# A decoder layer on one core: the next batch's first query and key projections placed in the heads' steps, the first weights split by column group

**Profile.** How to read it: one execution, slowest core, us unless ns; L and a number is a source line. 1 busy time by engine, 2 the same in 40 slices (tenths; PEclk the granted TensorE clock), 3 DMA queues, 4 the chain that set the end, 5 groups by cost and what they waited for, 6 DMA issues and landing times.

```text
span 1445.2 us, 18610 instructions
## 1 busy us (share of the span) xinstructions
PE 1364.3 (94%) x6792; PEld 1112.7 (77%) x6792; DVE 868.0 (60%) x1938; ACT 536.2 (37%) x1185; POOL 182.1 (13%) x200
## 2 busy tenths in 40 slices
PE   6889989988998779999999999999999999999997
PEld 5668867776876668888888888888888888888886
DVE  6676587487577658746547455556554546544555
ACT  2783594396278144323213123213123212212321
POOL 2222132122232125500000000000000000000000
PEclk9999999999999979999999999999999999999999
DMA  7714641860571044300011100010300101210100
GB/s 263 185 49 128 214 111 45 246 162 30 159 234 32 1 153 126 90 27 32 14 59 60 44 0 28 17 59 6 98 1 1 37 18 49 66 37 1 37 8 29
DMA packets 50987, 106.75 MB, mean 74 GB/s; under 512 B 6048, under 2 KB 11936, under 8 KB 49232
## 3 DMA queue, kind: packets, MB, share of 16 engines
q1 hardware_dynamic: 50896, 105.56, 24.3%
HBM read 73.99 MB, written 31.56 MB: 73 GB/s over the span
## 4 chain that ended last, share of the span: by engine, by line
PE 62%; DVE 1%; ACT 0%; DMA 0%; issue 0%; SPq 0%; POOLq 0%; POOL 0%; DVEq 0%
PE ring L1271 24%; PE acc L1342 24%; PE ring L1331 12%; PE ring L1295 1%; PE ring L1318 1%; PE acc L1388 1%; PE acc L1361 0%; DMA stage<-in_Wsu 0%; PE ring L1413 0%; DVE stats L1542 0%; DVE stage L1538 0%; DVE h_lo L1483 0%; DVE g_lo L1502 0%; DVE h L1496 0%; SPq L1127 0%
## 5 line engine op out<-in xcount | busy, mean ns | idle before, releaser
L1244 ACT ACTIVATE ring<-ring,b_sw 128x512 f32<-128x512 f32 x128 | 84.7, 662 | 375.7 <-PE ring L1331 375.7
L1496 DVE TENSOR_TENSOR h<-h,ring 128x512 f32<-128x512 f32 x128 | 87.5, 684 | 207.5 <-ACT ring L1244 207.4
L1271 PE MATMUL ring<-x_parts_hi,w_up_hi 128*128 128x512 f32 x512 | 201.5, 394 | 1.6 <-DVE w_up_lo L1454 1.0
L1271 PE MATMUL ring<-x_parts_lo,w_up_hi 128*128 128x512 f32 x512 | 199.9, 390 | 0.0
L1271 PE MATMUL ring<-x_parts_hi,w_up_lo 128*128 128x512 f32 x512 | 199.8, 390 | 0.0
L1230 ACT ACTIVATE h<-ring,b_up 128x512 f32<-128x512 f32 x128 | 88.2, 689 | 216.1 <-PE ring L1271 198.8
L475 ACT ACTIVATE a_probs<-a_probs,a_ntop 128x512 f32<-128x512 f32 (+3 forms) x256 | 140.5, 552 | 18.5 <-DVE a_ntop L811 17.7
L807 DVE CUSTOM_DVE_ANT_0 a_probs<-a_s,a_dist 128x512 f32<-128x512 f32 (+3 forms) x256 | 110.2, 486 | 45.8 <-PE a_s L662 44.6
L1482 DVE CAST h_hi<-h 128x512 fp32r<-128x512 f32 x128 | 54.4, 425 | 125.8 <-ACT h L1230 125.8
L1271 PEld LDWEIGHTS ring<-x_parts_hi,w_up_hi 128*128 128x128 f32 x512 | 96.5, 188 | 22.4 <-DVE w_up_lo L1454 1.8
L1271 PEld LDWEIGHTS ring<-x_parts_hi,w_up_lo 128*128 128x128 f32 x512 | 96.5, 189 | 20.4
(11 more groups left out here) (213 smaller groups left out, 2674.7 us busy)
## 6 DMA issues: line engine op xcount, KB each, us to landing
qk_parts<-a_nat SPq DMA_DIRECT2D x32, 512.0 KB, 3.1
a_stack_q<-qk_parts SPq DMA_DIRECT2D x48, 256.0 KB, 5.0
a_stack_k<-qk_parts SPq DMA_DIRECT2D x48, 256.0 KB, 6.5
wb<-expert_weights SPq DMA_DIRECT2D x48, 256.0 KB, 3.5
a_probs_t<-in_xt SPq DMA_DIRECT2D x4, 1024.0 KB, 5.0
a_x<-in_x SPq DMA_DIRECT2D x4, 1024.0 KB, 8.6
x_rows<-a_x SPq DMA_DIRECT2D x16, 256.0 KB, 6.2
stage<-x_rows SPq DMA_DIRECT2D x16, 256.0 KB, 4.9
```

Of the source, the lines that this page charges most:

```text
L1244: act.activation(z[:], z[:], ACT.Silu, bias=b_sw[:, sw_of(u), m:m + 1]).then_inc(s_silu, 1)
L1271: mm = pe.matmul(bank(c, (f"h{m}", u))[:], w_up[a][:, u, k, m * P:(m + 1) * P], xt[b][:, k, :], start=(k == 0 and n == 0), stop=(k == KT - ...
L1496: dve.tensor_tensor(h[:, m, :], h[:, m, :], bank(c, (f"z{m}", u))[:], ALU.mult).then_inc(s_zread, 1)
```

**Starting point.**

| what | value |
|---|---|
| time, median of 3 runs (lowest to highest) | 1448.63 us (1447.74 to 1449.4) |
| the profiled execution's own time | 1446.96 us |
| its span | 1445.2 us |
| busy share of the span: TensorE, weight loads, VectorE, ScalarE, GpSimd | 94%, 77%, 60%, 37%, 13% |
| first matmul of the program, first scores of head 0 | 10.36 us, 41.07 us |
| matmuls of a query or key projection of one group | 12 (4 row tiles by 3 products) |
| one ScalarE activation, 128x512 out of a PSUM bank (L1244, L1230) | 662 ns, 689 ns |
| one VectorE cast of 128x512 (L1482) | 425 ns |

**Reference program.**

```python
def _L0_attn_ref(x, Wqkv, bqkv, Wo, bo):
    qkv = x @ Wqkv + bqkv
    q, k, v = split_into_heads(qkv)
    scores = einsum('bhid,bhjd->bhij', q, k) / sqrt(32) + alibi_causal_bias(s, 16)
    out = einsum('bhij,bhjd->bhid', softmax(scores), v)
    return merge_heads(out) @ Wo + bo

def _L0_xattn_ref(x, ctx, Wq, bq, Wk, bk):
    query, key = ctx @ Wq.T + bq, ctx @ Wk.T + bk
    return einsum('bln,bmn->blm', x, softmax(query @ key.T))

x = layernorm(x + _L0_attn_ref(x, ...))
x = layernorm(x + _L0_xattn_ref(x, ctx, ...))
x = layernorm(x + _L0_ffn_ref(x, ...))   # two rounds, 2 shared and 6 routed experts
```

**Modification.**

- The query and key projections of group 0 for the next batch (24 matmuls) leave the dense half and go into steps 7 and 8 (query) and 11 and 12 (key) of the heads' half, six matmuls to a step; their evictions by ScalarE are in steps 8 and 12, and their high and low parts are made in steps 10 and 14. Those of group 1 stay in the dense half.
- The next batch's x is loaded into a buffer of its own at the start of the batch. Its high part is made by VectorE and its low part by GpSimd, one tile to a step in steps 4 to 7; before, ScalarE and VectorE did this in the dense half, from a buffer that shared memory with the transposed probabilities. The context too has its own buffer.
- In the setup, the query and key weights come as columns of group 0, of group 1, and the rest, and x tile by tile. Part of the splitting goes to ScalarE. The splitting of the cross-attention's weights and of Wo moves into the first batch's steps (VectorE in step 1, GpSimd in steps 8 to 11), and the residual's bias is added in other steps.

```diff
+        craw = sb("craw", [P, CT, S])
+        x_staged = sb("x_staged", [P, KT, S])
...
+        NEXT_AT = {7: [(0, 0), (0, 1)], 8: [(0, 2), (0, 3)], 11: [(1, 0), (1, 1)], 12: [(1, 2), (1, 3)]}
+        COPY_NEXT_AT = {st: tiles[-1][0] for st, tiles in NEXT_AT.items() if tiles[-1][1] == KT - 1}
+        SPLIT_NEXT_AT = {st + 2: w for st, w in COPY_NEXT_AT.items()}
+        SPLIT_X_AT, ADD_BIAS_AT = {4: 0, 5: 1, 6: 2, 7: 3}, {8: 0, 10: 1, 11: 2, 14: 3}
...
+            load_columns(0, 0, P, 0)
+            for k in range(KT):
+                sp.dma_start(x_staged[:, k, :], io["xt"][0, :, k, :]).then_inc(s_xfirst[k], 16)
+                if k == 1:
+                    load_columns(1, 0, P, 1)
...
-            sp.dma_start(v[:], io["w_qkv"][1]).then_inc(s_win[1], 16)
-            sp.dma_start(wv_staged, io["w_qkv"][2]).then_inc(s_win[2], 16)
-            sp.dma_start(wx_staged, io["w_x"]).then_inc(s_win[3], 16)
-            sp.dma_start(x[:], io["Wo"].rearrange("(k p) n -> p k n", p=P)).then_inc(s_win[4], 16)
+            for w in range(2):
+                load_columns(w, P, 2 * P, 2 + w)
+            sp.dma_start(wv_staged, io["w_qkv"][2]).then_inc(s_win[4], 16)
+            sp.dma_start(x[:], io["Wo"].rearrange("(k p) n -> p k n", p=P)).then_inc(s_win[6], 16)
+            for w in range(2):
+                load_columns(w, 2 * P, H, 7 + w)
+            sp.dma_start(wx_staged, io["w_x"]).then_inc(s_win[5], 16)
 
...
-            sp.wait_ge(s_wq, 7)
...
+            def entry(i, last):
+                if i:
+                    load_rows(i)
+                if i == 0:
+                    apart(sp, s_xlo, KT, s_passed["sp"])
+                sp.dma_start(craw[:], io["ctxt"][bass.ds(i, 1)].rearrange("o p k n -> (o p) k n")
+                             ).then_inc(s_craw, 16)
+                if not last:
+                    apart(sp, s_xlo, KT * i + KT, s_passed["sp"])
+                    sp.dma_start(x_staged[:], io["xt"][bass.ds(i + 1, 1)].rearrange("o p k n -> (o p) k n")
+                                 ).then_inc(s_xraw, 16)
...
-                    apart(sp, s_av, NG * i + NG, s_passed["sp"])
-                    sp.dma_start(x_staged, io["xt"][bass.ds(i + 1, 1)].rearrange("o p k n -> (o p) k n")
-                                 ).then_inc(s_xraw, 16)
...
+                    if i == 0 and 8 <= st < 8 + KT:
+                        k = st - 8
+                        pool.wait_ge(s_win[6], 16)
+                        pool.tensor_copy(w_o[0][:, k, :], x[:, k, :]).then_inc(s_wox, 1)
+                        pool.wait_ge(s_wox, k + 1)
+                        pool.tensor_tensor(w_o[1][:, k, :], x[:, k, :], w_o[0][:, k, :].bitcast(F32),
+                                           ALU.subtract).then_inc(s_wosplit, 1)
+                    if not last and st in SPLIT_NEXT_AT:
+                        low_qk(i + 1, 0, SPLIT_NEXT_AT[st])
+                    if not last and st in SPLIT_X_AT:
+                        k = SPLIT_X_AT[st]
+                        pool.wait_ge(s_xhi, KT * (i + 1) + k + 1)
+                        pool.tensor_tensor(xt[1][:, k, :], x_staged[:, k, :], xt[0][:, k, :].bitcast(F32),
+                                           ALU.subtract).then_inc(s_xlo, 1)
+                    if i == 0 and st == NH - 2:
+                        pool.wait_ge(s_wq, 9)
+                        pool.wait_ge(s_xin, 16)
                         for t in range(TT):
                             pool.tensor_tensor(x[:, t, :], x[:, t, :], o_bias[:], ALU.add).then_inc(s_xb, 1)
+                    if i and st in ADD_BIAS_AT:
+                        t = ADD_BIAS_AT[st]
+                        if t == 0:
+                            pool.wait_ge(s_xin, 16 * i + 16)
+                        pool.tensor_tensor(x[:, t, :], x[:, t, :], o_bias[:], ALU.add).then_inc(s_xb, 1)
                     if st == SPLIT_CONTEXT_AT:
                         for c in range(CT):
...
-                    for g in range(2):
-                        for w in range(2):
-                            low_qk(i + 1, g, w)
+                    for w in range(2):
+                        low_qk(i + 1, 1, w)
...
+                    if not last and st in COPY_NEXT_AT:
+                        w = COPY_NEXT_AT[st]
+                        copy_qk(i + 1, 0, w, slots, ("next", "qk"[w], 0))
...
-                    split_x(i + 1)
-                    copy_qk(i + 1, 0, 0, slots, ("next", "q", 0))
+                    copy_qk(i + 1, 1, 0, slots, ("next", "q", 1))
                 high("at", crosst)
                 if not last:
-                    for w, g in NEXT_QK[1:]:
-                        copy_qk(i + 1, g, w, slots, ("next", "qk"[w], g))
+                    copy_qk(i + 1, 1, 1, slots, ("next", "k", 1))
...
+            for w in range(2):
+                high_columns(w, P, 2 * P, 2 + w)
+            act.wait_ge(s_wq, 3)
             slots = Slots(None)
-            for g in range(2):
-                for w in range(2):
-                    copy_qk(0, g, w, slots, ("next", "qk"[w], g))
+            copy_qk(0, 0, 0, slots, ("next", "q", 0))
+            act.wait_ge(s_win[4], 16)
+            for k in range(KT):
+                act.activation(w_qkv[0][:, 2, k, :], wv_staged[:, k, :], ACT.Copy).then_inc(s_whi, 1)
+            copy_qk(0, 0, 1, slots, ("next", "k", 0))
+            copy_qk(0, 1, 0, slots, ("next", "q", 1))
+            for w in range(2):
+                high_columns(w, 2 * P, H, 7 + w)
+            copy_qk(0, 1, 1, slots, ("next", "k", 1))
...
+                    if not last and st in NEXT_AT:
+                        for w, k in NEXT_AT[st]:
+                            if w == 0:
+                                pe.wait_ge(s_xlo, KT * (i + 1) + k + 1)
+                            project_qk_tile(slots, ("next", "qk"[w], 0), w, 0, k)
...
-                    project_next_qk(i + 1, slots, NEXT_QK[:1])
+                    project_next_qk(i + 1, slots, NEXT_QK[2:3])
                 pe.wait_ge(s_px, TT * i + TT)
                 turn("at", lambda t, n: cross(t)[:, n * P:(n + 1) * P])
                 if not last:
-                    project_next_qk(i + 1, slots, NEXT_QK[1:])
+                    project_next_qk(i + 1, slots, NEXT_QK[3:])
...
-            pe.wait_ge(s_wq, 4)
-            project_v(slots, range(TT))
-            pe.wait_ge(s_prep, 3)
-
             pe.wait_ge(s_vb, 1)
-            pe.wait_ge(s_win[4], 16)
+            pe.wait_ge(s_win[6], 16)
             for k in range(KT):
                 mm = pe.matmul(av[:], inv_sb[:, k * P:(k + 1) * P], x[:, k, :], start=(k == 0),
                                stop=(k == KT - 1))
             mm.then_inc(s_vwo, 1)
-            pe.wait_ge(s_wq, 7)
+            pe.wait_ge(s_wv, KT)
+            project_v(slots, range(TT))
...
+                    if i == 0 and st == 1:
+                        dve.wait_ge(s_win[5], 16)
+                        dve.tensor_copy(w_x[0][:], wx_staged).then_inc(s_wxhi, 1)
+                        dve.wait_ge(s_wxhi, 1)
+                        dve.tensor_tensor(w_x[1][:], wx_staged, w_x[0][:].bitcast(F32), ALU.subtract).then_inc(s_wq, 1)
+                        dve.wait_ge(s_wv, KT)
+                    if i == 0 and st == 3:
+                        dve.wait_ge(s_vwo, 1)
+                        dve.tensor_tensor(o_bias[:], o_bias[:], av[:], ALU.add).then_inc(s_wq, 1)
...
+                    if not last and st in SPLIT_X_AT:
+                        k = SPLIT_X_AT[st]
+                        if k == 0:
+                            dve.wait_ge(s_a, slots.filled(("k", NG - 1)))
+                            dve.wait_ge(s_xraw, 16 * i + 16)
+                        dve.tensor_copy(xt[0][:, k, :], x_staged[:, k, :]).then_inc(s_xhi, 1)
                     if st in SPLIT_QK_AT:
                         w, g = SPLIT_QK_AT[st]
                         high_qk(i, g, w)
+                    if not last and st in SPLIT_NEXT_AT:
+                        high_qk(i + 1, 0, SPLIT_NEXT_AT[st])
...
-                    if t == 1 and not last:
-                        split_x(i + 1)
                 norm(0)
                 if not last:
-                    high_qk(i + 1, 0, 0)
+                    high_qk(i + 1, 1, 0)
                 lows("at", crosst)
                 if not last:
-                    for w, g in NEXT_QK[1:]:
-                        high_qk(i + 1, g, w)
+                    high_qk(i + 1, 1, 1)
                 lows("x1t", att)
                 for t in range(TT):
...
-            split_weight([part[:, 0] for part in w_qkv], wq_staged, 0)
-            split_x(0)
+            split_weight([part[:, 0, :, 0:P] for part in w_qkv], wq_staged[:, :, 0:P], 0)
+            split_x(0, 0, 2)
+            split_weight([part[:, 1, :, 0:P] for part in w_qkv], wk_staged[:, :, 0:P], 1)
+            split_x(0, 2, KT)
             dve.wait_ge(s_prep, 1)
             dve.wait_ge(s_cst, 16 * 4)
```

(88 more changed lines are left out.)

41 lines of the change are left out of this document (24 added, 17 removed).

**Estimate beforehand.** TensorE was taken to limit the dense half, ScalarE and VectorE to be nearly full in the heads' half. Net 2.2 us three times (6.6) plus 4.4 in the setup made 11 us, 1448.6 to 1437.6; predicted 1438, range 1430 to 1445.

**Outcome.** Change in run time: -0.23%.

The kernel became slightly faster: median 1445.34 us (14 runs, 1441.21 to 1448.19) against 1448.79 (14 runs, 1446.23 to 1451.58), ratio 0.9977 with a 95% interval of 0.9967 to 0.9987. The forecast was 1438, range 1430 to 1445. The profiled execution took 1441.21 us with a span of 1439.5, and was the fastest of the 14; the profiled execution of before was at 1446.96, nearer to its median. So a profile that shows 5.7 us gained stands for a median that gained 3.4, and both have to be explained.

The account below looks back on a forecast made before the run.

Parts of the forecast that it names:

- The dense half: Each of three batches: 24 matmuls leave, 5.5 us of TensorE go, of which 5 us were expected to show.
- The first norm: Dense half: the 24 matmuls that stay cover 5.5 us, against a 5.4 us wait for this norm in the last batch.
- The setup: Before the first scores: first matmul at about 5 us instead of 10.36, partly eaten by slower matmuls and new waits; 4.4 us gained.
- The heads' half: Steps taking the moved work: added matmuls, evictions and casts cost 2.8 us a batch, leaving net 2.2 us, three times.
- ScalarE's two evictions: Heads' half: two more evictions of about 0.66 us each, where ScalarE has no slack; part of the 2.8 us.
- VectorE's six casts: Heads' half: six more casts of 0.43 us, three where VectorE is nearly full; part of the 2.8 us.
- TensorE's matmuls: Heads' half: six matmuls, 1.4 us, about fit a step's idle time; 2.4 us free over four steps, 2.7 to be taken.

**Why the prediction was wrong.**

The direction was right, the size was not: 11 us were forecast and 3.4 measured. The main cause is that the heads' half of a batch (the 20 steps with the scores of its 16 heads) grew by 4.8 us, and by 5.4 in batch 0, where 2.8 were forecast. What the forecast had left out of it is GpSimd: its operations hold a small operation of VectorE, on which the chain of each head depends, for 3.8 us in all in batches 1 and 2 each, against 1.9 before.

- **The dense half.** The forecast took 5 us off each of three batches, since 24 matmuls at 0.23 us leave a half in which TensorE is the limit. Measured: 49.5 to 44.1 us, 5.4 or 5.5 in each batch. The first norm stayed covered. This step was right.
- **The setup.** The forecast took 4.4 us off, from an earlier first matmul. Measured in the profiled execution: the first scores at 34.6 us in place of 41.1, so 6.5 us, and 4.8 to 6.2 in the profiled executions of eight other kernels with the same setup. The size was about right, but not the way to it. The first matmul was forecast at about 5 us, with a part of that gain eaten behind it; it started at 6.98 (10.36 before), and the time from there to the first scores did not grow but fell from 30.7 to 27.6 us, with TensorE idle for 0.5 us of it and not 2.2.
- **The heads' half: the step that failed.** "I put this at 2.8 us a batch" weighed ScalarE's two evictions, VectorE's six casts and TensorE's matmuls, and put GpSimd's added work at nothing. It measured 4.8 in batches 1 and 2 (70.1 to 74.9). With the matmuls cut to two, the step in which the first six stand became 1.4 us shorter, but the stretch from head 11 to head 15, which holds twelve of them, took the same 16.5 us. With VectorE's four casts of x cut, 0.5 us came back. GpSimd's share is larger: with its four subtractions for x cut from 512 to 8 columns the half fell from 74.9 to 73.1 us, with its four bias additions cut from 74.9 to 73.3. It has 7.6 us more to do in each heads' half (19.2 to 26.8), more than any other engine got.
- **How GpSimd costs.** VectorE scales the row maxima of a head, 4 columns, in 0.17 us, and the exponentials wait for that. Where a subtraction of GpSimd is under way, the scaling takes 0.95 us and ends 0.03 us after it; with the subtractions cut to 8 columns it takes 0.17 again. What that gives back is what the half gives back: the scaling is shorter by 0.78, 0.78 and 0.32 us in three steps, and the intervals between the heads' scores behind it by 0.78, 0.77 and 0.30. With the bias additions cut the two falls are 1.66 us for the scaling and 1.6 for the half. Held time in all went from 1.9 to 3.8 us a batch. That these 1.9 us are the 2.0 by which the forecast was short is an estimate, since no run took the holds out of the kernel before. The Trainium skill, page "SBUF — State Buffer", section "Who interferes with whom", says that GpSimd's only port pair is VectorE's second one, that a copy, cast or tensor_scalar of VectorE can take it too, in a two-port mode, and that whichever of the two is issued first has it for the whole instruction while the other "fully blocks". The trace agrees with that rule: in both pairs read here GpSimd's subtraction starts first (176.37 before 176.72 us, 180.26 before 180.61), and VectorE's operation ends 0.03 us after it.
- **Batch 0 and the median.** The change put batch 0's bias additions, 5.0 us in one piece, at step 14, ahead of low parts that TensorE needs, and beside a scaling of VectorE. TensorE's two waits at the end of that half grew from 1.28 and 1.03 us to 1.88 and 1.49. The interval from head 15's scores to the output projection grew from 14.0 to 15.5 us at full clock, but to 17.0 to 18.3 in the other six of the seven profiled executions with these additions at step 14, where the granted clock fell to 1.2 GHz. With these additions at step 17, where GpSimd is idle, and nothing else changed, it took 14.0 us and the median fell from 1445.3 to 1440.9. So about 4 us of the median were lost by this place (the ratios to the kernel before are 0.9977 and 0.9949, with intervals of 0.9967 to 0.9987 and 0.9928 to 0.9970), and the profiled execution of the change, the fastest of its 14, had missed most of that. That the clock is what the other executions lost there is argued from the profiled ones; their own traces are not there.
- **Batch 3.** The forecast gave it no change, and had no term for the clock anywhere. It took 72.7 us in place of 70.1, at a mean clock of 0.95; an execution with the same order of work in it, whose clock stayed up, took 70.3, and with the bias additions back in one piece it took 70.1.

By the profiled executions the sum is: setup 6.5 and dense halves 16.5 us gained, heads' halves 15.0 lost in batches 0 to 2 and 2.6 in batch 3, and 0.3 gained after it, which makes, within rounding, the 5.6 us by which the experts' part began earlier. For the forecast it was 4.4 and 15 gained against 8.4 lost.

Two other explanations were tried and are small. The moved matmuls were put into TensorE's idle time ahead of the second transposes of their step: the time rose from 1445.3 to 1450.9 us, and a part of that rise is time at the lower clock. And ScalarE's evictions were put ahead of the exponentials, which removed a wait of 1.5 us for a shared PSUM bank: two intervals lost 1.8 and 2.0 us, the next ones took 3.0 back.

What stays open: the parts were cut one at a time and not together, so that they add up to the 4.8 us (1.8 for subtractions, 0.5 for casts, 1.3 for the matmuls, 0.8 for the place of the evictions, and a part of the 1.6 for the additions, which the kernel before had too) is argued and not shown.

**What to carry to other kernels.**

When work moves into steps that look idle, add up the engine that nobody calls a limit as well: here GpSimd, busy 13% of the span, set the price through the operations of VectorE that it holds, and an operation of 0.17 us on the chain took 0.95 us. Give GpSimd's long operations a slot in which VectorE has nothing urgent, as with the additions that went from step 14 to step 17, and look at what stands behind them in GpSimd's own order. Where a change leaves TensorE longer gaps, compare medians and not one profile: the profiled execution can be the lucky one.

**What the runs showed of the hardware that was not expected.**

- A small operation of VectorE is held to the end of one operation of GpSimd, and not longer: in the kernel before the scaling of step 6 took 0.95 us and ended 0.03 us after the first of GpSimd's four bias additions, though the other three stood right behind it.
- The same schedule meets either clock. After waits of 1.88 and 1.49 us with some 1.3 us of transposes between, nine matmuls took 2.34 us in one execution (clock 1.00) and 4.19 in another (clock 0.68 over the stretch); after waits of 1.28 and 1.02 us they took 2.34. The Trainium skill, page "TensorE: Matmul & The Clock Gate", section "A second HAM failure mode: psum-queue depth-cycling", tells of another kernel, in which frequent short idle times between groups of matmuls make the clock swing between its two levels. The trace agrees as far as it goes: two short gaps in a row stood ahead of this fall, the longer 1.88 us, and in one execution of seven the clock did not fall behind them.
- Taking TensorE's work away need not save time. With 22 matmuls a batch less, the heads' half of batch 1 took 76.8 us and not 74.9 in the one execution; two of its intervals, 5.6 us in place of 4.2 and 15.6 in place of 14.0, lay partly at the lower clock. That the missing work brought the clock down is not shown: with all work in place and only the evictions moved, the second of these intervals took 15.4.
- The unchanged kernel varies with the clock too: of 37 executions beside the experiments, the 16 with a mean clock of 0.989 or more took 1447.0 us on average, and those with 0.985 or less 1451.7. The 3.4 us between the two kernels are less than this, so single executions could not have told them apart.
